# A transformer's last stage on one core: attention scores and the scores for their maxima issued in turns, and a reordered front

### What does this kernel compute?

```python
def _L1_ffn_ref(x, W_qkv, b_qkv, W_gate, b_gate, W_experts, b_experts):
    NUM_HEADS = 16
    TOP_K = 2
    ...
    qkv = (x @ W_qkv + b_qkv).reshape(B, S, 3, H, hd)
    q, k, v = (qkv[:, :, 0], qkv[:, :, 1], qkv[:, :, 2])
    attn = jnp.einsum('bqhd,bkhd->bhqk', q, k) / jnp.sqrt(jnp.asarray(hd, x.dtype))
    attn = jax.nn.softmax(attn, axis=-1)
    attn_out = jnp.einsum('bhqk,bkhd->bqhd', attn, v).reshape(B, S, D)
    gate = jax.nn.softmax(x @ W_gate + b_gate, axis=-1)
    top_g, top_i = jax.lax.top_k(gate, TOP_K)
    combine = jnp.sum(jax.nn.one_hot(top_i, E, dtype=x.dtype) * top_g[..., None], axis=2)
    expert_out = jnp.einsum('bsd,edf->bsef', x, W_experts) + b_experts
    moe_out = jnp.einsum('bsef,bse->bsf', expert_out, combine)
    return attn_out + moe_out
x = _layernorm(x + _L1_ffn_ref(x, ...), axis=-1)
```

### What does the change do?

The two kinds of scores are issued in turns: in each half of a step, two heads' scores and the maxima's scores of the two other heads alternate over the two tiles of the sequence, into four banks (two of the scores, banks 6 and 7 for the maxima). The order of the halves is first heads 0 and 1 of the scores with heads 2 and 3 of the maxima, then the reverse. The turned maxima, the turned outputs, the biases of items 1 to 3 and the values of item 1 go into the spare bank in the middle of the step, between the product with V and the second half, and the experts' matmul comes last. VectorE reduces the second maxima before it adds up the experts' outputs. In the front the same matmuls stand in another order, and of the four bias products only the first is left there.

```diff
                 pe.wait_ge(*S["xT_kept"].at(now, 5 * ITEMS + 2))
                 turn_in(now, 3)
-                max_scores(now, 0)
-                max_scores(now, 1)
+                first_maxima(now, 0)
                 pe.wait_ge(*S["xT_kept"].at(now, 5 * ITEMS + 4))
                 for it in items:
                     for t in tiles:
 ...
                         mm = pe.matmul(PS[:, 0, at:at + EXPERTS], lhsT=m_xT[it][:, t * P:(t + 1) * P],
                                        rhs=W("m_wg"), start=True, stop=True)
                 mm.then_inc(*S["logits"].up(now))
+                first_maxima(now, 1)
                 pe.wait_ge(*S["q_kept"].at(now, ITEMS + 1))
                 queries(now, 1, 1)
                 pe.wait_ge(*S["m_k_kept"].at(now, 1))
                 keys(now, 1, 2)
-                max_scores(now, 2)
-                max_scores(now, 3)
+                first_maxima(now, 2)
                 queries(now, 2, 3)
                 pe.wait_ge(*S["q_kept"].at(now, ITEMS + 2))
                 keys(now, 2, 1)
-                max_scores(now, 4)
-                max_scores(now, 5)
+                first_maxima(now, 3)
                 pe.wait_ge(*S["m_k_kept"].at(now, 2))
                 queries(now, 3, 2)
                 pe.wait_ge(*S["q_kept"].at(now, ITEMS + 3))
                 keys(now, 3, 3)
-                max_scores(now, 6)
-                max_scores(now, 7)
                 pe.wait_ge(*S["m_k_kept"].at(now, 3))
                 values(now, 0, PS[:, 1, :])
+                rows_of_maxima(now, 0)
+                pe.wait_ge(*S["m_v_kept"].at(now, 1))
+                pe.wait_ge(*S["q_kept"].at(now, 2 * ITEMS))
+                pe.wait_ge(*S["m_k_kept"].at(now, ITEMS))
+                for part in sides:
+                    scores_and_maxima(now, 0, None, part)
                 pe.wait_ge(*S["w_made"].at(now, 2))
                 for it in items:
-                    mm = pe.transpose(PS[0:TILES * EXPERTS, 0, it * P:(it + 1) * P],
+                    mm = pe.transpose(PS[0:TILES * EXPERTS, 4, it * P:(it + 1) * P],
                                       m_w[it].rearrange("p t e -> p (t e)"), ident)
                 mm.then_inc(*S["turned"].up(now))
-                rows_of_maxima(now, 0)
                 pe.wait_ge(*S["m_wT_kept"].at(now, 1))
-                pe.wait_ge(*S["q_kept"].at(now, 2 * ITEMS))
-                bias(now, 0, 2)
-                pe.wait_ge(*S["m_k_kept"].at(now, ITEMS))
-                bias(now, 1, 3)
-                pe.wait_ge(*S["m_v_kept"].at(now, 1))
-                bias(now, 2, 1)
-                bias(now, 3, 0)
-                pe.wait_ge(*S["m_acc"].at(now, ITEMS))
-                scores(now, 0)
+                bias(now, 0, 5)
                 for g in range(ALL_SETS):
                     heads_step(now, g)
                 pe.wait_ge(*S["m_quad_kept"].at(now, ALL_QUADS))
 ...
                 mm.then_inc(*S["m_heads"].up(now))
 
             def heads_step(now, g):
+
                 i, n, m = g // SETS, g % SETS, g + AHEAD
-                if g + 1 < ALL_SETS:
-                    scores(now, g + 1)
-                if m < ALL_SETS:
-                    max_scores(now, 2 * m)
+                new = g + 1 if g + 1 < ALL_SETS else None
+                ahead = m if m < ALL_SETS else None
+                scores_and_maxima(now, new, ahead, 0)
                 attend(now, g)
+                spare_of_step(now, g)
+                scores_and_maxima(now, new, ahead, 1)
                 moe_step(now, g)
-                if m < ALL_SETS:
-                    max_scores(now, 2 * m + 1)
-                if n % 2 == 0 and g // 2 + 1 < ALL_QUADS:
+                if n == 6 and 0 < i < ITEMS - 1:
                     pe.wait_ge(*S["m_moe_sum"].at(now, 4 * (g + 1)))
-                    rows_of_maxima(now, g // 2 + 1)
-                if n % 2 and i:
-                    pe.wait_ge(*S["m_moe_sum"].at(now, 4 * (g + 1)))
+                    values(now, i + 1, spare_bank)
+
+            def spare_of_step(now, g):
+
+                i, n = g // SETS, g % SETS
+                pe.wait_ge(*S["m_moe_sum"].at(now, 4 * g))
+                if n % 2 == 0:
+                    if g == 0:
+                        pe.wait_ge(*S["m_acc"].at(now, 1))
+                    if g // 2 + 1 < ALL_QUADS:
+                        rows_of_maxima(now, g // 2 + 1)
+                elif i:
+                    if n == 7 and i < ITEMS - 1:
+                        pe.wait_ge(*S["m_v_kept"].at(now, i + 2))
                     pe.wait_ge(*S["m_quad_kept"].at(now, QUADS * i))
                     tokens_first(i - 1, n // 2, spare_bank).then_inc(*S["m_heads"].up(now))
-                if n == 5 and i + 1 < ITEMS:
-                    if i:
-                        pe.wait_ge(*S["m_attention"].at(now, TILES * (i - 1) + n // 2 + 1))
-                    else:
-                        pe.wait_ge(*S["m_moe_sum"].at(now, 4 * (g + 1)))
-                    values(now, i + 1, spare_bank)
-
-            def max_scores(now, s):
-
-                m, two = s // 2, (2 * (s % 2), 2 * (s % 2) + 1)
+                elif n == 5:
+                    values(now, 1, spare_bank)
+                else:
+                    bias(now, 1 + n // 3, 5)
+
+            def first_maxima(now, m):
+
+                pe.wait_ge(*S["m_QK"].at(now, m // IB + 1))
+                if m:
+                    pe.wait_ge(*S["m_max_read"].at(now, 2 * m))
+                for t in range(HALF):
+                    for part in sides:
+                        mm = two_maxima(m, part, t)
+                        if t == HALF - 1:
+                            mm.then_inc(*S["m_max_scores"].up(now))
+
+            def two_maxima(m, part, t):
+
                 i, q, b = m // SETS, m % SETS // IB, m % IB
                 j = i % 2
-                pe.wait_ge(*S["m_QK"].at(now, QUADS * i + q + 1))
-                if s >= 2 * AHEAD:
-                    pe.wait_ge(*S["m_max_read"].at(now, s))
-                elif s >= 2:
-                    pe.wait_ge(*S["m_max_read"].at(now, s - 1))
-                for t in range(HALF):
-                    at = b * T + t * P
-                    for h in two:
-                        lanes = slice(LANES * h, LANES * (h + 1))
-                        mm = pe.matmul(max_banks(s)[:, h % 2, t * T:(t + 1) * T], lhsT=m_Q[j][lanes, q, at:at + P],
-                                       rhs=m_K[j][lanes, q, b * T:(b + 1) * T], start=True, stop=True)
-                mm.then_inc(*S["m_max_scores"].up(now))
+                at = b * T + t * P
+                for h in range(2 - 2 * part, 4 - 2 * part):
+                    lanes = slice(LANES * h, LANES * (h + 1))
+                    mm = pe.matmul(max_banks(2 * m + part)[:, h % 2, t * T:(t + 1) * T], lhsT=m_Q[j][lanes, q, at:at + P],
+                                   rhs=m_K[j][lanes, q, b * T:(b + 1) * T], start=True, stop=True)
+                return mm
+
+            def two_scores(g, part, k):
+
+                i, q, b = g // SETS, g % SETS // IB, g % IB
+                j = i % 2
+                at = b * T + k * P
+                for h in range(2 * part, 2 * part + 2):
+                    lanes = slice(LANES * h, LANES * (h + 1))
+                    mm = pe.matmul(PS[:, h, k * T:(k + 1) * T], lhsT=m_K[j][lanes, q, at:at + P],
+                                   rhs=m_Q[j][lanes, q, b * T:(b + 1) * T], start=True, stop=True)
+                return mm
+
+            def scores_and_maxima(now, g, m, part):
+
+                if g is not None:
+                    pe.wait_ge(*S["m_q_less"].at(now, g // IB + 1))
+                    if g:
+                        pe.wait_ge(*S["m_exp"].at(now, 4 * (g - 1) + 2 * part + 2))
+                if m is not None:
+                    pe.wait_ge(*S["m_QK"].at(now, m // IB + 1))
+                    pe.wait_ge(*S["m_max_read"].at(now, 2 * m + part))
+                for k in range(HALF):
+                    if g is not None:
+                        mm = two_scores(g, part, k)
+                        if k == HALF - 1:
+                            mm.then_inc(*S["m_scores"].up(now, 2))
+                    if m is not None:
+                        mm = two_maxima(m, part, k)
+                        if k == HALF - 1:
+                            mm.then_inc(*S["m_max_scores"].up(now))
 ...
-            def scores(now, g):
-
-                i, q, b = g // SETS, g % SETS // IB, g % IB
-                j = i % 2
-                pe.wait_ge(*S["m_q_less"].at(now, QUADS * i + q + 1))
-                for two in ((0, 1), (2, 3)):
-                    if g > 0:
-                        pe.wait_ge(*S["m_exp"].at(now, 4 * (g - 1) + two[1] + 1))
-                    for k in range(HALF):
-                        at = b * T + k * P
-                        for h in two:
-                            lanes = slice(LANES * h, LANES * (h + 1))
```

(81 more changed lines are left out.)

### What did one profiled run look like?

The page is one execution under the profiler, slowest core; times in us unless marked ns, Lnnn a source line. Parts: engine busy times, 40 slices in busy tenths (PEclk is TensorE's granted clock), DMA queues, the critical chain, the costliest instruction groups (busy, mean ns, idle before and its releaser), DMA issues.

```text
span 1729.9 us, 30171 instructions
## 1 busy us (share of the span) xinstructions
PE 1438.7 (83%) x11984; PEld 1013.8 (59%) x11984; DVE 1238.2 (72%) x2497; ACT 921.0 (53%) x1831; POOL 326.5 (19%) x277
## 2 busy tenths in 40 slices
PE   4496999999877778888856789999997878888886
PEld 2355777777655444555435477777775645455553
DVE  1867899999756755656566779999988575555565
ACT  3453677777535544533363547777775444443332
POOL 0030444243311010000001134333233121000000
PEclk9797999999988978989987979999999887798998
DMA  9800111111000000000000001111010000000000
GB/s 298 249 25 4 52 44 41 31 44 28 23 7 8 3 1 1 1 1 1 1 25 1 1 28 48 38 41 44 28 29 19 1 0 1 1 1 1 1 1 25
DMA packets 79066, 51.84 MB, mean 30 GB/s; under 512 B 5968, under 2 KB 76521, under 8 KB 78672
## 3 DMA queue, kind: packets, MB, share of 16 engines
q1 hardware_dynamic: 74832, 41.82, 8.1%
q0 software_dynamic: 4096, 8.11, 1.7%
HBM read 19.20 MB, written 31.00 MB: 29 GB/s over the span
## 4 chain that ended last, share of the span: by engine, by line
PE 61%; DVE 31%; issue 4%; ACT 2%; SPq 1%; DMA 0%; POOL 0%; POOLq 0%; DVEq 0%; ACTq 0%
PE PS L804 7%; DVE arena L1831 4%; PE PS L1079 4%; PE PS L1056 4%; PE PS L1113 4%; PE PS L1095 3%; DVE xs L1975 3%; PE PS L763 3%; DVE arena L2001 3%; PE PS L747 3%; PE PS L791 3%; PE PS L498 2%; PE PS L812 2%; DVE stats L1504 2%; PE PS L843 2%
## 5 line engine op out<-in xcount | busy, mean ns | idle before, releaser
L1975 DVE TENSOR_REDUCE xs<-PS 128x4 f32<-128x1024 f32 x128 | 156.0, 1224 | 126.9 <-PE PS L1056 126.9
L1448 ACT ACTIVATE arena<-PS 128x512 f32<-128x512 f32 x256 | 135.2, 600 | 209.4 <-PE PS L1079 209.4
L1056 PE MATMUL PS<-arena 32*128 32x256 f32 x1024 | 142.6, 415 | 14.0 <-DVE xs L1975 11.7
L2140 POOL TENSOR_SCALAR arena<-arena 128x512 f32<-128x512 f32 x56 | 83.2, 1485 | 322.6 <-ACT arena L1311 322.6
L1056 PEld LDWEIGHTS PS<-arena 32*128 32x128 f32 x1024 | 96.0, 200 | 77.8 <-issue 67.3
L804 PE MATMUL PS<-arena 128*128 128x128 f32 (+1 forms) x1024 | 127.9, 278 | 12.7 <-DVE arena L1831 12.7
L804 PEld LDWEIGHTS PS<-arena 128*128 128x128 f32 x1024 | 119.1, 191 | 24.9 <-DVE arena L1831 24.7
L1079 PE MATMUL PS<-arena 32*128 32x256 f32 x1024 | 91.2, 445 | 39.4 <-DVE arena L1982 35.4
L2001 DVE SCALAR_TENSOR_TENSOR arena<-PS,r_w,arena 128x128 f32<-128x128 f32 x224 | 66.4, 344 | 74.5 <-PE PS L1113 74.5
L1831 DVE TENSOR_TENSOR arena<-PS,consts 128x1024 f32<-128x1024 f32 x64 | 78.3, 1224 | 41.8 <-PE PS L791 41.8
L2182 POOL TENSOR_TENSOR arena<-arena 128x512 f32<-128x512 f32 x8 | 10.1, 1268 | 500.6 <-DVE arena L2001 500.6
(11 more groups left out here) (268 smaller groups left out, 3547.5 us busy)
## 6 DMA issues: line engine op xcount, KB each, us to landing
sent<-zero SPq DMA_DIRECT2D x8, 1024.0 KB, 10.3
made<-zero SPq DMA_DIRECT2D x8, 1024.0 KB, 10.3
made<-arena SPq DMA_DIRECT2D x60, 128.0 KB, 1.8
arena<-sent SPq DMA_DIRECT2D x52, 128.0 KB, 2.1
weights<-w_pack SPq DMA_DIRECT2D x1, 3592.0 KB, 11.5
x_in<-x SPq DMA_DIRECT2D x8, 256.0 KB, 5.8
out<-xs SPq DMA_DIRECT2D x8, 256.0 KB, 2.4
consts<-const_pack SPq DMA_DIRECT2D x1, 1320.0 KB, 13.5
```

Of the source, the lines that this page charges most:

```text
L1056: mm = pe.matmul(max_banks(s)[:, h % 2, t * T:(t + 1) * T], lhsT=m_Q[j][lanes, q, at:at + P], rhs=m_K[j][lanes, q, b * T:(b + 1) * T], sta ...
L1448: act.activation(m_P[i % 2][:, 4 * (g % 2) + h].rearrange("p k t -> p (k t)"), PS[:, h, :], ACT.Exp, scale=float(SD) ** -0.5).then_inc(*S[ ...
L1975: v.tensor_reduce(mx.rearrange("p t h -> p h t"), max_banks(s).rearrange("p h (t k) -> p h t k", k=T), AX.X, ALU.max, negate=True).then_in ...
L2140: pool.tensor_scalar(g_ln[u % 2][:, 0], g_ln[u % 2][:, 0], 1e18, None, ALU.min).then_inc(*S["g_cut_qk"].up(now))
```

### What were the times without the change?

| | before |
|---|---|
| time, median of 3 (lowest to highest) | 1735.02 us (1729.64 to 1741.49) |
| profiled execution: time / span | 1731.84 us / 1729.9 us |
| TensorE matmul busy | 1438.7 us, 83% |
| TensorE weight load busy | 1013.8 us, 59% |
| VectorE busy | 1238.2 us, 72% |
| ScalarE busy | 921.0 us, 53% |
| 640 to 690 us (first steps of round one): TensorE / VectorE busy, granted clock | 42.87 / 22.87 us of 50, 0.81 |
| 690 to 860 us (the other steps of round one): TensorE / VectorE busy, granted clock | 147.06 / 98.39 us of 170, 0.96 |

### Did it help?

The edit saved 5.7% of the run time.

The changed kernel takes 1637.53 us, median of four runs (1635.28 to 1640.13), against 1738.16 us (1729.64 to 1741.49) for the kernel before over its four runs. The ratio is 0.943, with a 95% interval of 0.939 to 0.947: about 100 us, or 5.7%, faster. The profiled execution has a span of 1633.2 us, 96.7 us less than before.

The account below looks back on a forecast made before the run. The prediction took a TensorE-VectorE loop in the last stage as the bound: steps 1.33 us shorter save 74 us over 56 steps, the front about 8, together 82, less 10 for the clock, giving 1663 us, range 1638 to 1695.

Parts of the forecast that it names:

- Two heads at a time cost more per record than four: Last stage, TensorE: scores and maxima's scores, two heads at once, about 98 ns a record; product with V, four heads, 63 ns.
- Two heads of each kind alternate, so four row groups work: Each half step: alternating two heads of each kind uses four row groups, 2.10 us a step for what took 3.13.
- A part of 1.05 us: Half step on TensorE: 16 records of scores and maxima's scores take 1.05 us, with two such parts in a step.
- The new limit, one reduction on the one pair of banks: Between second part and next step's first: one 1.23 us reduction, about 1.45 us with handover; the experts' 1.07 us fits under.
- The front, 8 us forecast: Before the steps: loses most of four bias products' 5.42 us, three moving into steps with room; about 8 us in two rounds.
- The clock: Whole kernel: denser TensorE work may lower the granted clock, which varied between 0.81 and 0.96; 10 us given back.
- The price of the way to the other side: Steps: four row groups overlap no better than two, parts 1.7 us, reduction exposed, about 1755 us; slower by over 1%: 0.04.

### Why was the prediction right on the step and too small in the whole?

The kernel takes 1637.53 us; 1663 us was forecast, with 1638 to 1695 as range, so the time lies half a microsecond under the range's lower end. A gain of 72 us was forecast, and 100 us came.

**The main cause** is that in each half of a step the scores of two heads and the maxima's scores of the two other heads (16 records, called a part here) now occupy all four groups of 32 rows of TensorE, together with the new order of the step. With both kinds on the same two heads, all else as changed, a part takes 1.99 us instead of 1.08 and the kernel 1760.95 us, 123 us more; 56 steps, each 1.65 us longer, are 92 us of it, and the rest goes together with a lower granted clock. With different heads but the old order of the step the kernel takes 1679.72 us, 42 us more than changed. These gains were not measured independently: in the old order the short parts bring 0.91 us for a pair of steps, and the new order brings another 1.50 us, because the experts' sums and the correction of the queries leave the chain. The new order with the old pairing of heads was not run.

**"Two heads at a time cost more per record than four": right for the maxima, wrong for the scores.** The prediction took scores and maxima's scores together as pairs of heads, 98 ns a record. The scores already ran on four groups before: 16 records in 1.09 to 1.16 us, 68 to 73 ns each, though the program has heads 0 and 1 first and 2 and 3 behind them. Only the maxima's scores were slow, 8 records in 0.83 us in the chain of waits, 104 ns each. The sum did not suffer, since it used the total of 3.13 us for the 32 records.

**"Two heads of each kind alternate, so four row groups work": the four groups count, not the alternation.** With the scores' matmuls all ahead of the maxima's in each part, the kernel took 1639.86 us and a part 1.09 us.

**A part of 1.05 us: right.** It is 1.08 us, 68 ns a record. On small matmuls, the Trainium skill ("TensorE: Matmul & The Clock Gate", Part 3: Packing small matmuls) says that matmuls of 32 contracted rows that lie in distinct row groups run concurrently. The trace agrees: four records, two of each kind, start within 0.02 us of each other at 691.30 us, and on two groups the same 16 records take 1.99 us.

**The new limit, one reduction on the one pair of banks: right.** From the end of a second part to the next step's first, 1.45 us were forecast and 692.38 to 693.91, 1.53 us, measured; the experts' matmul and the sum of their outputs lie under it and under the next part. The step comes to 5.28 us at full clock, 5.15 us forecast. Over 56 steps that is 68 us saved, where 74 us were forecast.

**The front, 8 us forecast: about 10 us.** With the old front and the changed steps the kernel took 1647.69 us. By the medians that is 10.2 us, with intervals that overlap. Of the 6.5 and 7.8 us by which the first product with V came earlier in the two rounds, that run shows 4.5 and 6.1 us as the front's.

**The clock: the step that failed.** The prediction gave back 10 us, as TensorE's work becomes denser. The opposite came. The granted clock between the first and the last product with V was 0.95 and 0.93 in the two rounds before and is 0.99 in both now; single steps of round one before took 8.68, 8.61 and 11.41 us, at a granted clock of 0.81, 0.82 and 0.69, where their likes took 7.10, 7.10 and 8.02 us, 6.5 us less in all, and such stretches are gone apart from the first step. Of the 40.1 us saved in round one from the first product with V to the last normalisation (219.3 us before, 179.2 us after), 6 us are not explained by 28 steps at 1.21 us, and of 42.9 us in round two (1500.9 us to the span's end before, 1447.1 us to it after) 9 us are not: about 15 us in all. With the 10 us given back that is 25 of the 28 us by which the gain was larger than forecast. The steps brought 6 us less than forecast and the front 2 us more; what is left, about 7 us, is not accounted for, and 3 of it lie between the two medians of before, 1735.02 us at the forecast and 1738.16 us over four runs. That the clock belongs to it is read from the rows; no run changed the clock alone.

**The price of the way to the other side: close, in part by luck.** Four row groups that do not overlap better than two were to give parts of 1.7 us and a time of 1755 us; the kernel with the same heads in both kinds, where they cannot, took 1760.95 us. But with parts of 1.7 us a step of the prediction's own terms is 1.7 + 1.00 + 0.60 + 1.7 + 1.45 = 6.45 us, no longer than the 6.48 us before, and 1755 us does not follow from it. The measured part was 1.99 us and the step 6.93 us, and a stretch of 57 us in round two ran at a granted clock of 0.50, which was not in the price.

### What carries over to other kernels?

Matmuls that contract over 32 rows should be paired by the rows they use: put work of other row groups, even of another computation, into the same stretch, and do not trouble with the exact order within it. Then look at what the shorter stretches leave on the chain, since 1.50 of the 2.41 us gained in a pair of steps here came when, with the parts already short, the sums and corrections of another engine were moved off the chain. An arrangement that moves the first work forward can still be slower, as the new front was with the old steps: read the granted clock of the stretch before counting it as a gain.

### What did the runs show of the hardware that was not expected?

Matmul records of different row groups start out of the order of the program. With four float32 matmuls of the scores (eight records, two row groups) ahead of four of the maxima's scores on the other two groups, the first of the latter started 0.03 us after the first of the former and ahead of their third record at 690.87 us, and all 16 records took 1.09 us. In one row group, records follow each other 0.21 us apart, so eight of them ahead, four in each of two groups, would have held the others back by over 0.8 us. In the kernel before, the program even has a wait between the scores of heads 0 and 1 and those of heads 2 and 3, and all 16 records took 1.09 to 1.16 us. The Trainium skill ("TensorE: Matmul & The Clock Gate", Part 3, The mechanism) says that only weight loads are pulled ahead and that matmuls start and end in program order. The starts in this trace and the length of the part say otherwise for these matmuls; whether the ends keep the order is not shown, as matmul ends are modelled in the profile.

The granted clock did not follow the density of TensorE's work in a simple way. Between the first and last product with V of round one it was 0.99 in the changed kernel (TensorE busy 153.8 of 169.4 us), 0.99 in the run with the old order of the step (156.65 of 188.9 us), 0.95 before (181.5 of 209.5 us), 0.91 with the old step and the new front (191.3 of 219.4 us), and 0.96 with the same heads in both kinds (204.8 of 217.2 us), where the low stretch lay in its first two steps, of 12.34 and 7.72 us. In round two of that last kernel TensorE was busy for the whole 57.2 us from 1502.1 to 1559.3 us, and the granted clock was 0.50 all through. The kernels with the scores apart from the maxima's scores fell to the lower of the two levels (1.2 GHz, against 2.4 GHz) again and again in the steps, and those with different heads in a part did not after the first step. Why stays open; no run changed the pauses alone.
